# Selectors of all aggregations compare with node numbers in SBUF, and a fourth PSUM bank takes step products

## The edit

The copy of the node numbers into bank 3 and the wait for it are gone, all three aggregations read the numbers from `C.iota` in SBUF, and `banks` is 4 in each.

```diff
-    banks = 4 if counting else 3
+    banks = 4
...
-    if counting:
-        grid = C.iota[:, 0:path.nodes]
-    else:
-        grid = bank[3][:, 0:path.nodes]
+    grid = C.iota[:, 0:path.nodes]
...
-    zeroed_act, zeroed_pool, laid = C.event("G_zero_act"), C.event("G_zero_pool"), C.event("node_grid")
+    zeroed_act, zeroed_pool = C.event("G_zero_act"), C.event("G_zero_pool")
...
     def on_dve():
         for token in ready:
             dve.wait_ge(*token)
-        if not counting:
-            dve.tensor_copy(grid, C.iota[:, 0:path.nodes]).then_inc(*laid.inc())
-            dve.wait_ge(*laid(1))
         for s in range(AHEAD):
             select(s)
```

## The program it belongs to

```python
def _rel_graph_conv(h, src, dst, etypes, norm, basis, comp, bias, loop_w, apply_relu):
    n = h.shape[0]
    hb = jnp.einsum('nd,bdo->bno', h, basis)
    coef = comp[etypes]
    m = coef[:, 0, None] * hb[0][src]
    for b in range(1, basis.shape[0]):
        m = m + coef[:, b, None] * hb[b][src]
    m = m * norm[:, None]
    agg = jax.ops.segment_sum(m, dst, num_segments=n)
    out = agg + bias + h @ loop_w
...
# layer 1: 8 bases, 32 relations
weight = jnp.einsum('rb,bio->rio', w_comp, bases)
msg = jnp.einsum('ni,rio->rno', x, weight)[etype, src] * norm
out = jax.ops.segment_sum(msg, dst, num_segments=n_nodes) + h_bias
```

## Baseline

| what | value |
|---|---|
| median of 3 runs | 3173.16 us (3171.28 to 3173.49) |
| the profiled execution's time | 3168.56 us |
| its span | 3167.1 us |
| chain that ended last, by engine | PE 77%, DVE 11%, DMA 4% |
| chain, share of L888 (the product of a step) | 16% |
| adds of steps (L993), first to last | `L0a` 47 to 340 us, `L0b` 527 to 795 us, `L1` 931 to 1225 us, rounded |
| steps: `L0a`, `L0b`, `L1` | 208, 208, 248 |
| one selector (L940), median | 347 ns with the numbers in SBUF (`L0a`), 346 ns with them in PSUM (`L0b`, `L1`) |
| one add (L993), mean | 687 ns |
| four steps' products (8 matmuls) where nothing stops them | 3.44 us |
| first matmul of `L0b` and of `L1` | released by the landing of gathered rows |

### One profiled run, no edit

One profiled execution on the slowest core, in us unless ns is written; L12 is line 12 of the kernel. 1 busy time (PEld: TensorE's weight loads), 2 busy tenths in 40 slices (PEclk: granted clock), 3 DMA queues, 4 the chain that ended last, 5 costly groups with the idle time before them and its releaser, 6 DMA issues.

```text
span 3167.1 us, 44248 instructions
## 1 busy us (share of the span) xinstructions
PE 2981.4 (94%) x14658; PEld 2175.7 (69%) x14658; DVE 2092.7 (66%) x5078; ACT 1276.3 (40%) x2250; POOL 1166.5 (37%) x938
## 2 busy tenths in 40 slices
PE   5898998999979999999999999999999999999999
PEld 3333675444753356876458998789988899789987
DVE  7999323887348864255367678667776777767777
ACT  4666432001340033342154455345543555435554
POOL 4666236665356643441104022511135101441022
PEclk8999998999989999999999999999999999999999
DMA  2555523565236643324003001210014001130012
GB/s 81 161 163 162 174 78 122 164 170 156 79 115 169 175 129 102 96 76 145 21 30 107 12 34 50 84 53 15 31 50 129 15 8 64 43 103 15 8 64 79
DMA packets 129587, 279.39 MB, mean 88 GB/s; under 512 B 22727, under 2 KB 45575, under 8 KB 128339
## 3 DMA queue, kind: packets, MB, share of 16 engines
q0 software_dynamic: 40320, 132.15, 14.9%
q1 hardware_dynamic: 87602, 141.76, 14.4%
q10 hardware_dynamic: 1440, 2.62, 0.2%
HBM read 227.85 MB, written 27.48 MB: 81 GB/s over the span
## 4 chain that ended last, share of the span: by engine, by line
PE 77%; DVE 11%; DMA 4%; issue 3%; ACT 2%; POOL 2%; SPq 1%; DVEq 0%; another core or an unknown queue 0%; POOLq 0%; ACTq 0%
PE bank L888 16%; PE bank L155 15%; PE bank L157 15%; PE bank L156 15%; PE bank L2487 5%; PE bank L2151 2%; PE bank L1791 2%; PE bank L863 2%; DMA yT_lo<-yT_new_lo 2%; DVE G L993 1%; DVE y_tile L2103 1%; DVE y_tile L2105 1%; DVE x_stats L2086 1%; PE bank L1059 1%; DVE x_L L2318 1%
## 5 line engine op out<-in xcount | busy, mean ns | idle before, releaser
L888 PE MATMUL bank<-gathered,selector 128*128 x1328 | 655.3, 617 | 67.9 <-SPq L851 32.6
L993 DVE TENSOR_TENSOR G<-G,bank 128x512 f32 x664 | 456.1, 687 | 147.9 <-PE bank L888 114.2
L888 PEld LDWEIGHTS bank<-gathered,selector 128*128 128x128 f32 x1328 | 227.0, 193 | 340.8 <-issue 330.8
L2575 ACT CAST probT<-bank 128x512 fp32r<-128x512 f32 (+2 forms) x480 | 212.1, 516 | 263.3 <-PE bank L2487 262.4
L1459 POOL TENSOR_TENSOR weight_parts<-weight_ring,weight_parts 128x512 fp32r<-128x512 f32 x130 | 186.8, 1437 | 303.0 <-ACT weight_parts L1392 303.0
L1418 DVE TENSOR_TENSOR lhs_parts<-G,lhs_parts 128x640 fp32r<-128x640 f32 x122 | 102.3, 839 | 296.0 <-ACT lhs_parts L1390 295.8
L2657 DVE CUSTOM_DVE_ANT_0 prob<-bank,count_by_src 128x512 f32<-128x512 f32 (+1 forms) x480 | 258.3, 588 | 58.6 <-PE bank L157 58.6
L2583 DVE TENSOR_TENSOR probT<-bank,probT 128x512 fp32r<-128x512 f32 (+2 forms) x480 | 254.1, 585 | 52.5 <-ACT probT L2575 49.7
L873 ACT COPY G<-bank 128x512 f32<-128x512 f32 x160 | 82.2, 657 | 501.1 <-PE bank L863 497.4
L155 PE MATMUL bank<-weight_parts,lhs_parts 128*128 128x512 f32 x680 | 268.0, 394 | 12.6 <-POOL weight_parts L1459 7.8
L156 PE MATMUL bank<-weight_parts,lhs_parts 128*128 128x512 f32 x680 | 266.0, 391 | 0.0
(11 more groups left out here) (295 smaller groups left out, 6813.5 us busy)
## 6 DMA issues: line engine op xcount, KB each, us to landing
weight_ring<-in_L_gnn_basis SPq DMA_DIRECT2D x64, 256.0 KB, 2.7
weight_ring<-in_L_gnn_bases SPq DMA_DIRECT2D x64, 256.0 KB, 2.7
x_L<-x_rows SPq DMA_DIRECT2D x50, 256.0 KB, 4.5
x_rows<-x_L SPq DMA_DIRECT2D x50, 256.0 KB, 5.7
yT_hi<-yT_new_hi SPq DMA_DIRECT2D x4, 2560.0 KB, 11.0
yT_lo<-yT_new_lo SPq DMA_DIRECT2D x4, 2560.0 KB
count_rows<-count SPq DMA_DIRECT2D x10, 642.0 KB, 9.0
count_by_dst<-count_rows SPq DMA_DIRECT2D x10, 642.0 KB, 4.7
```

What stands on the lines that cost most here:

```text
L888: pe.matmul(bank[s % banks][:], sel[:, s % SELECTORS, :], xs[:, ds(slot[s % BATCH], 1), :].rearrange("p t d -> p (t d)"), start=True, stop ...
L993: dve.tensor_tensor(g, g, bank[s % banks][:], ALU.add).then_inc(*added.inc())
L2575: ins = act.copy(hi, of)
```

## Timing with the edit

Run time stayed within half a per cent, down by 0.41%.

The kernel after takes 3159.04 us (median of 8 runs, 3151.5 to 3167.79) against 3173.32 us before (median of 8, 3169.66 to 3181.69). The ratio is 0.9959, with a 95% interval of 0.9946 to 0.9972: 13 us faster.

A forecast was written before the change was run, and what follows sets the result against it. The prediction took VectorE to set L1's pace before the transposes, products and transposes to bind TensorE later, and both engines to be close to full in L0b. L0b's 4 us and L1's 1 us made 5 us: 3168 us, range 3160 to 3174.

The forecast's parts named there:

- only the bank counts: L0b and L1: selectors cost the same from SBUF or PSUM (347 against 346 ns), the dropped copy saves nothing.
- The size of L0b: L0b: the fourth bank lets TensorE run one add, 0.90 us, further ahead before a burst; gain 4 us.
- the ceiling: L0b: at most TensorE's idle 8.8 us of 150 can be won, about 14 us over some 230 us.
- a third of it: L0b: closely following bursts and stops leave no time to fill the bank, so 4 us of about 14 is won.
- bursts of work are what the bank covers: L0b: own-product matmul pairs at four steps in fifteen, or extra VectorE work at others; adds stand 20.2 us behind products.
- VectorE sets the pace in L1: L1 before the transposes: adds every 0.90 us, a product needs 0.86 us; the bank gains 1 us in L1.
- VectorE's stops in L1 are its own standstill: L1: the 1.72 us idle and nearly all of 15 us are VectorE's own, not TensorE's; another bank saves none.
- The way to a slower end: L1: gathers and VectorE's standstills move into transposes, 1.7 us more in each of five, about 3181 us; slower by over 0.2%: 0.09.

## Review

### Why the kernel became faster, and what the prediction missed

The prediction had 3168 us, 5 us faster, with 0.55 on no change beyond 0.2% and 0.36 on a larger gain; measured were 13 us, 0.41%. The direction was right, the size less than half. Scaled by the ratio, 0.9959 x 3173.16 = 3160.2 us, the time lies just inside the lower edge of the range of 3160 to 3174, and the median of the eight runs, 3159.04, just outside: that the range holds it is partly luck.

**The main cause is the fourth bank in L0b.** L0b is the second aggregation of layer 0, with the layer's own product beside it; L1 is the one of layer 1. With the bank L0b lasts 260.4 us in place of 268.7, from first to last add, at a mean granted clock of 0.97 in both. With the fourth bank in L0b alone, on a base that holds its tile numbers in 16 bits, L0b lasted 259.7 us against 268.8, and the kernel was 0.20% faster. On a third base, with asserted tile numbers, L0b was 272.8 against 278.3 us and the kernel 6 us faster in the median.

**That only the bank counts** (selectors as dear from SBUF, the copy off the path) was right: with the numbers in SBUF and three banks, on the base with asserted tile numbers, the kernel took 3233.35 us against 3232.64 of its base, with intervals of some 5 us either way. A selector became 5 ns dearer (345 to 350 ns mean in L0b); no effect on the time shows.

**The size of L0b was the step that failed.** The prediction took TensorE's idle time from its busy time, 8.8 of 150 us, as the ceiling, 14 us over some 230 us of L0b (it lasts 268.7), and a third of it, 4 us, as the gain. The stage gained 8.3 and 9.1 us on two bases and 5.5 us on the third. So the term that failed is the third, for which no row was given: measured, it was four to six tenths of that ceiling. The ceiling was also read from the wrong rows. Matmuls overlap and their ends are modelled, so their busy time covers gaps in which the next product waits for its bank: for the same 416 matmuls it fell from 204.0 to 200.5 us when they waited less. Counted from weight loads that start within 0.45 us of the add that frees their bank, TensorE lost 36.7 us before full banks in L0b before and 22.7 us after, in 89 and 49 products of 208. So the wait was 36.7 us where the busy time showed 14, and of these about a quarter was won. The Trainium skill, Perfetto Trace Analysis, section Identifying the Most-Contended Engine, says that "matmul busy % (`TensorMatrix` occupancy) is not a good measure of how close you are to roofline", and names the busy share of the weight loads as one of two measures to use instead. The trace agrees: in 150 us of L0b before, matmuls show 141.23 us busy, 94%, and weight loads 63.86 us, 43%.

**That bursts of work are what the bank covers** was borne out only in part for the one burst that was tried. The own product puts a matmul pair on TensorE at four steps in a row; with these pairs spread over every third step and three banks, L0b fell by 2.7 us and the kernel by 0.3 us in the median (the interval reaches 6 us), against 9.1 and 4.6 us for the bank. The time lost before full banks fell nearly as much (23.9 us to 14.1, with the bank to 11.5), so that loss is not what the stage has to gain. Which of the other unevennesses the bank covers in L0b (VectorE's extra work, coefficient matmuls, signals that come late) wasn't separated.

**That VectorE sets the pace in L1** held: before, TensorE stood before full banks 79.8 us in L1, for 209 of 248 products, and with four banks 67.3 us, but the stage did not become shorter (288.5 and 290.2 us, some 2 us of the latter being clock). With the fourth bank in L1 alone, on the base with 16-bit numbers, it was 287.9 us against 290.7, and the kernel 0.11% faster, with an interval that overlaps that of the base. Predicted was 1 us; 1.4 us by medians, 3.5 by ratios were measured. The bank is waited for by the engine that has time to spare there.

**That VectorE's stops in L1 are its own standstill** was wrong in its cause. In the trace of before, the 1.72 us that VectorE idled ahead of the add at 1018.97 us were put down by the prediction to VectorE itself, because that product had been issued three loads back. The trace's semaphore records show that the products' signals were late (they hold 173 of L1's 248 signals before and 181 after, so which signal is whose is read from the order of loads and adds):

```
before  first weight loads of products  1014.53  1015.43  1016.33  1017.37
        signals of finished products    1016.02  1018.84  1018.91  1018.96
after   first weight loads of products  1029.20  1030.10  1031.11  1031.92  1032.82
        signals of finished products    1031.28  1034.82  1034.89  1034.96  1035.00
```

The product loaded at 1014.53 is signalled 1.49 us later; the next three, issued 0.90 us and more apart, are signalled within 0.12 us. Three products can't end that close, since one takes 0.86 us, so the first of them must have been done earlier and their signals held back. With four banks four signals come together, one for each bank, and VectorE stops for 2.11 us. So the profile's word, that VectorE waited for TensorE, was right, and the prediction overruled it wrongly. Its consequence stood all the same: another bank doesn't shorten such a stop, as the four signals show, and VectorE's idle time ahead of L1's adds did not fall (69.7 and 72.1 us).

**The way to a slower end**, stops moved into L1's transposes, didn't come about in the times: the kernel with the fourth bank in L1 alone was not slower than its base. In the base with assertions, though, the bank in L0b alone gained 6 us and the whole change 0.2 us. What went with that loss was TensorE's clock, which the prediction hadn't named: with the bank in L1 too, 13.6 us of clock were missing in 100 us of L1, and all five executions had a mean granted clock of 0.979 to 0.982, against 0.984 to 0.986 for the bank in L0b alone. What lowers the clock there is open; on the base with 16-bit numbers the bank in L1 did not (0.985 to 0.988).

L0b's 6 us and L1's 3.5 us make 0.31% beside the 0.41% of the whole (0.28 to 0.54); the sizes agree within their intervals, and no further cause is shown.

### What to carry to other kernels

Look for a wait for PSUM banks in when the weight loads start after the adds that free the banks, not in the matmuls' busy time: 94% busy hid 36.7 us of it. That wait is a bound and not a price. A bank more gave more than half of the wait it took away where the matmul engine is the path (L0b, 14 us less wait, 8.3 us of time) and little where the adder is (L1, 12.5 us less wait, no time in one pair of traces); spreading other matmuls took 9.8 us of wait away in L0b for 2.7 us. Compare the granted clock of every execution before reading a difference: on one base a lower clock went with the loss of the whole gain. Before overruling the profile's releaser, look at the signals themselves.

### What the runs showed of the hardware that was not expected

Signals of finished matmuls can come late and together: three within 0.12 us with three banks, four within 0.18 us with four, while VectorE stands still for 1.72 and 2.11 us, each read from one stop. What holds them back is open.

A load of four 16-bit numbers into TensorE's registers took 992 ns, one of four 32-bit numbers 332 ns. Asserting a loaded number took 151 + 18 ns on the same sequencer; 664 of these there and 480 on GpSimd's made the kernel 50 us slower.

With asserted numbers, five executions with four banks in L1 ran at a mean granted clock of 0.979 to 0.982, four with three banks at 0.984 to 0.986.
